# A GRU with residual on one core: the r and m products with the state as standing operand in four column tiles, turned by one 256-column transpose; z as before; the mixing done by scans

### What does this kernel compute?

```python
def step(h, x_t):
    fused = sigmoid(concatenate([x_t, h], -1) @ w_W + w_b)
    r, z = split(fused, 2, axis=-1)          # each 8 x 512
    m = x_t @ wx_W + wx_b + r * (h @ wh_W + wh_b)
    h_new = z * h + (1.0 - z) * tanh(m)
    return h_new, h_new
out = x + scan(step, h0, x over time)
```

### What was edited?

The products of z keep their form. Those of r and m swap operands: the 24 columns of the three h parts of one chunk are loaded as weights into one of four column tiles of the array (32 columns each), and 256 columns of weights (128 of r, 128 of m) move past it. There are 4 chunks x 3 weight parts x 4 tiles = 48 such instructions, and 48 of z with 24 moving columns. The results lie with the batch on partitions, so one VectorE transpose over 256 columns (in blocks of 32x32) turns r and m together, from PSUM into PSUM, beside a slot with the addend. r and m of all channels are then each summed by one instruction; the multiplication of m's sum by r with the addition of the x part, and the mixing of h, become scans over interleaved arrays; h is kept in triples for that, its parts side by side. ScalarE copies h into a compact tile that the z products read. GpSimd no longer multiplies z with h. The instructions of a step no longer interleave the two halves as before. The 48 products of x with the weights are spread over 15 of 16 steps. Inputs, weights and output are ordered anew on the host.

```diff
-    R, Z, M = range(GATES)
+    R, M, Z = range(GATES)
...
+    S = STEPS - 1
+    TILES = P // Q
+    RM = 2 * P
...
-    X_PLAN = [x_list[X_PER_STEP * s:X_PER_STEP * (s + 1)] for s in range(STEPS)]
+    X_FROM = [-(-len(x_list) * s // (STEPS - 1)) for s in range(STEPS)] + [len(x_list)]
+    X_PLAN = [x_list[X_FROM[s]:X_FROM[s + 1]] for s in range(STEPS)]
...
+    PITCH = B + Q
+    SLOTS = PARTS + 1
+    TRI = 3
+    REGION = HB * TRI
+    HALF = PARTS * REGION + 2
...
+        h = sb("h", [P, STEPS, HALVES, HALF], F32)
...
+        pre_z = sb("pre_z", [P, HALVES, HC, B], F32)
+        m_by = sb("m_by", [P, HALVES, HB, 2], F32)
+        m_add = sb("m_add", [P, HALVES, HB, 2], F32)
+        m_pre = sb("m_pre", [P, HALVES, HB, 2], F32)
+        h_by = sb("h_by", [P, HALVES, HB, TRI], F32)
+        h_moving = sb("h_moving", [P, HALVES, HC, PARTS * B], BF16)
...
-        X_BANK = GATES * HALVES
-        def bank(o, g):
-            return GATES * o + g
-        def slots(o, g):
-            return ps[:, bank(o, g), 0:HC * SLOTS * B].rearrange("p (c s b) -> p c s b", c=HC, s=SLOTS)
-        h_bf = h[:, :, :, :, :].bitcast(BF16)
-        def h_half(part, s, o):
-            return h[:, part, s, HC * o:HC * (o + 1), :]
-        def h_half_top(part, s, o):
-            return h_bf[:, part, s, HC * o:HC * (o + 1), 1::2]
-        def cb(ap):
-            return ap.rearrange("p (c b) -> p c b", c=HC)
+        RM_BANK, R_TERMS, M_TERMS, Z_BANK, X_BANK = 0, 1, 2, 3, 5
+        def terms(g):
+            return ps[:, R_TERMS + g, 0:KC * PITCH].rearrange("p (c w) -> p c w", w=PITCH)
+        def mid(part, s, o):
+            at = 1 + part * REGION
+            return h[:, s, o, at:at + REGION].rearrange("p (i w) -> p i w", w=TRI)[:, :, 1]
+        h_bf = h[:, :, :, :].bitcast(BF16)
+        def mid_top(part, s, o):
+            at = 2 * (1 + part * REGION)
+            return h_bf[:, s, o, at:at + 2 * REGION].rearrange("p (i w) -> p i w", w=2 * TRI)[:, :, 3]
+        def parts_of(s, k):
+            o, ci = divmod(k, HC)
+            at = 2 * (1 + TRI * ci + 1) + 1
+            step = 2 * TRI * HC
+            return h_bf[:, s, o, at:at + step * (PARTS * B - 1) + 1:step]
+        def by_chunk(a, slot):
+            return a[:, :, :, slot].rearrange("p o (b c) -> p o c b", c=HC)
+        def both_parts_of(s, o):
+            at = 2 * (1 + 1) + 1
+            step = 2 * TRI
+            return h_bf[:, s, o, at:at + step * (PARTS * HB - 1) + 1:step].rearrange("p (i c) -> p c i", c=HC)
+        def z_slots(o):
+            return ps[:, Z_BANK + o, 0:HC * SLOTS * B].rearrange("p (c s b) -> p c s b", c=HC, s=SLOTS)
...
+            def rm_products(ks, s):
+                for k in ks:
+                    for part in range(PARTS):
+                        for j in range(TILES):
+                            mm = pe.matmul(ps[Q * j:Q * j + PARTS * B, RM_BANK, 0:RM],
+                                           parts_of(s - 1 if s else S, k),
+                                           wh[:, part, k, j * RM:(j + 1) * RM],
+                                           start=(k == 0 and part == 0),
+                                           stop=(k == KC - 1 and part == PARTS - 1),
+                                           tile_position=(0, Q * j))
+                return mm
+            def z_products(o):
+                for ci in range(HC):
+                    col = 2 * D + (HC * o + ci) * P
+                    for k in range(KC):
                         for part in range(PARTS):
-                            mm = pe.matmul(ps[:, bank(o, g), ci * SLOTS * B:(ci * SLOTS + PARTS) * B],
-                                           wh[:, part, k, col:col + P], h_bf[:, :, s - 1 if s else STEPS - 1, k, 1::2],
+                            mm = pe.matmul(ps[:, Z_BANK + o, ci * SLOTS * B:(ci * SLOTS + PARTS) * B],
+                                           wh[:, part, k, col:col + P], h_moving[:, k // HC, k % HC, :],
                                            start=(ci == 0 and k == 0 and part == 0),
...
             def step(t0, s):
                 nxt = held(pe, t0 + (s + 1))
                 pe.wait_ge(h_ready[0], nxt)
-                pe.wait_ge(refilled[0], nxt)
-                products(0, R, ALL, FIRST, s)
-                products(0, Z, ALL, FIRST, s)
-                products(0, M, ALL, FIRST, s)
-                pe.wait_ge(refilled[1], nxt)
-                products(1, R, ALL, FIRST, s)
-                products(1, Z, range(1), FIRST, s)
+                rm_products(range(HC), s)
                 pe.wait_ge(h_ready[1], nxt)
-                for g in range(GATES):
-                    products(0, g, ALL, SECOND, s).then_inc(product[0][g], 1)
-                products(1, Z, range(1, HC), FIRST, s)
-                products(1, M, ALL, FIRST, s)
-                for g in range(GATES):
-                    products(1, g, ALL, SECOND, s).then_inc(product[1][g], 1)
+                rm_products(range(HC, KC), s).then_inc(rm_done, 1)
+                pe.wait_ge(h_moved, nxt)
+                pe.wait_ge(xz_placed, nxt)
+                for o in range(HALVES):
+                    z_products(o).then_inc(z_done[o], 1)
...
+            def place_xr(which, s):
+                act.activation(terms(R)[:, :, 0:B], xg[:, which, s, R].rearrange("p a c b -> p (a c) b"), ACT.Copy)\
+                    .then_inc(xr_placed, 1)
+            def place_xz(which, s):
+                dst = ps[:, Z_BANK:Z_BANK + HALVES, 0:HC * SLOTS * B] \
+                    .rearrange("p o (c s b) -> p o c s b", c=HC, s=SLOTS)[:, :, :, PARTS, :]
+                src = xg[:, which, s, Z].rearrange("p a (o c) b -> p (a o) c b", c=HC)
+                act.activation(dst, src, ACT.Copy).then_inc(xz_placed, 1)
+            def update(o, nxt):
+                act.wait_ge(z_summed[o], nxt)
+                act.activation(h_by[:, o, :, 2].rearrange("p (b c) -> p c b", c=HC), pre_z[:, o, :, :], ACT.Sigmoid)\
+                    .then_inc(z_ready[o], 1)
+            def new(o, s, nxt):
+                act.wait_ge(m_pre_ready[o], nxt)
+                n_twice = h[:, s - 1 if s else S, o, 1:1 + REGION].rearrange("p (i w) -> p i w", w=TRI)[:, :, 0::2]
+                act.activation(n_twice, m_pre[:, o, :, 1].unsqueeze(2).to_broadcast([P, HB, 2]), ACT.Tanh)\
+                    .then_inc(tanh_ready[o], 1)
+            def move_h(o, s, count):
+                act.wait_ge(h_ready[o], count)
+                return act.activation(h_moving[:, o, :, :], both_parts_of(s, o), ACT.Copy)
             def step(t0, s, this, other, unit0, last):
                 nxt = held(act, t0 + (s + 1))
-                if s == 0:
-                    empty(UNITS - 1, this, unit0 - UNITS)
+                act.wait_ge(r_summed, nxt)
+                act.activation(by_chunk(m_by, 1), pre_r[:, :, :].rearrange("p (o c) b -> p o c b", c=HC), ACT.Sigmoid)\
+                    .then_inc(r_ready, 1)
+                update(0, nxt)
+                new(0, s, nxt)
+                update(1, nxt)
+                new(1, s, nxt)
+                if s < S:
+                    place_xr(this, s + 1)
+                    place_xz(this, s + 1)
                 elif not last:
-                    for u in X_ENDS[s - 1]:
+                    place_xr(other, 0)
+                    place_xz(other, 0)
+                if s < S or not last:
+                    nxt2 = held(act, t0 + (s + 2))
+                    move_h(0, s, nxt2)
+                    move_h(1, s, nxt2).then_inc(h_moved, 1)
+                if not last:
+                    for u in X_ENDS[s]:
                         empty(u, other, unit0)
-                for o in range(HALVES):
-                    act.wait_ge(pre_ready[o][R], nxt)
-                    act.activation(r_gate[:, o, :], pre[:, o, R, :], ACT.Sigmoid).then_inc(r_ready[o], 1)
-                    act.wait_ge(pre_ready[o][Z], nxt)
-                    act.activation(z_gate[:, o, :], pre[:, o, Z, :], ACT.Sigmoid).then_inc(z_ready[o], 1)
-                    act.activation(one_minus_z[:, o, :], pre[:, o, Z, :], ACT.Sigmoid, scale=-1.0)\
-                        .then_inc(omz_ready[o], 1)
-                    if s == 0 and o == 0:
-                        act.wait_ge(xg_ready, unit0)
-                    act.wait_ge(m_pre_ready[o], nxt)
-                    act.activation(n_tanh[:, o, :], m_pre[:, o, :], ACT.Tanh).then_inc(tanh_ready[o], 1)
-                    if not (last and s == STEPS - 1):
-                        refill(o, xg[:, this, s])
-            act.wait_ge(bias_loaded, 3 * 16)
-            act.activation(n_tanh[:, 0, 0:KC], bias_h[:, :], ACT.Sigmoid)
-            for o in range(HALVES):
-                cm = bias_h[:, HC * o:HC * (o + 1)].unsqueeze(2).to_broadcast([P, HC, B])
-                last_cm = act.activation(slots(o, M)[:, :, PARTS, :], cm, ACT.Copy)
-            last_cm.then_inc(cm_placed, 1)
+                    if s == S - 1:
```

(194 more changed lines are left out.)

127 lines of the change are left out of this document (35 added, 92 removed).

### Where does the old version spend its time?

The page is one execution under the profiler, slowest core; times in us unless marked ns, Lnnn a source line. Parts: engine busy times, 40 slices in busy tenths (PEclk is TensorE's granted clock), DMA queues, the critical chain, the costliest instruction groups (busy, mean ns, idle before and its releaser), DMA issues.

```text
span 2353.8 us, 181864 instructions
## 1 busy us (share of the span) xinstructions
PE 2293.2 (97%) x76800; PEld 2273.5 (97%) x76800; DVE 1506.0 (64%) x8208; ACT 1017.0 (43%) x5528; POOL 474.9 (20%) x2117
## 2 busy tenths in 40 slices
PE   5999999999999999999999999999999999999988
PEld 5999999999999999999999999999999999999987
DVE  4666666666666666666666666666666666666666
ACT  4444444444444444444444444444444444444433
POOL 0212122122122222221222222222222212222111
PEclk8999999999999999999999999999999999999985
DMA  4210000000000000000000000000000000000000
GB/s 166 72 26 9 9 9 9 4 9 9 9 9 4 9 9 9 9 9 4 9 9 9 9 4 9 9 9 9 9 4 9 9 9 9 4 9 9 9 9 9
DMA packets 37292, 33.16 MB, mean 14 GB/s; under 512 B 1856, under 2 KB 34624, under 8 KB 36672
## 3 DMA queue, kind: packets, MB, share of 16 engines
q1 hardware_dynamic: 36672, 23.10, 3.2%
HBM read 14.70 MB, written 8.39 MB: 10 GB/s over the span
## 4 chain that ended last, share of the span: by engine, by line
PE 94%; DVE 3%; issue 1%; ACT 0%; DMA 0%; SPq 0%; DVEq 0%
PE ps L203 77%; PE ps L191 17%; DVE h L380 1%; DVE zn L364 1%; DVE h L370 0%; DVE h L375 0%; DMA wx<-in_wx_W 0%; DVE m_pre L358 0%; DVE pre L345 0%; ACT n_tanh L297 0%; DVE m_terms L353 0%; SPq L161 0%; ACT wh L313 0%; ACT xg L276 0%; SPq L162 0%
## 5 line engine op out<-in xcount | busy, mean ns | idle before, releaser
L203 PEld LDWEIGHTS ps<-h,wh 128*128 128x128 bf16 x73728 | 1948.3, 96 | 51.8 <-issue 21.7
L203 PE MATMUL ps<-h,wh 128*128 128x24 bf16 x73728 | 1960.6, 174 | 32.6 <-DVE h L380 14.8
L345 DVE TENSOR_REDUCE pre<-ps 128x16 f32<-128x64 f32 x2048 | 456.5, 223 | 509.0 <-PE ps L203 468.8
L289 ACT ACTIVATE r_gate<-pre 128x16 f32<-128x16 f32 x1024 | 221.0, 216 | 829.4 <-DVE pre L345 776.2
L463 POOL TENSOR_TENSOR zh<-z_gate,h 128x16 f32<-128x16 f32 x1024 | 226.9, 222 | 1576.3 <-ACT z_gate L291 1576.3
L191 PE MATMUL ps<-x_sb,wx 128*128 (+1 forms) x3072 | 486.2, 297 | 22.7 <-DMA wx<-in_wx_W 20.2
L191 PEld LDWEIGHTS ps<-x_sb,wx 128*128 128x128 f32 x3072 | 399.0, 199 | 23.1 <-issue 20.2
L297 ACT ACTIVATE n_tanh<-m_pre 128x16 f32<-128x16 f32 x1024 | 220.6, 215 | 286.5 <-DVE m_pre L358 286.5
L358 DVE TENSOR_REDUCE m_pre<-m_terms 128x16 f32<-128x80 f32 x1024 | 305.6, 298 | 17.9 <-issue 0.3
L364 DVE TENSOR_TENSOR zn<-one_minus_z,n_tanh 128x16 f32<-128x16 f32 x1024 | 179.3, 175 | 183.8 <-ACT n_tanh L297 183.8
L291 ACT ACTIVATE z_gate<-pre 128x16 f32<-128x16 f32 x1024 | 221.0, 216 | 170.2 <-DVE pre L345 125.5
(11 more groups left out here) (12 smaller groups left out, 9.9 us busy)
## 6 DMA issues: line engine op xcount, KB each, us to landing
x_sb<-in_x SPq DMA_DIRECT2D x32, 256.0 KB, 3.7
out_h<-y SPq DMA_DIRECT2D x32, 256.0 KB, 2.6
wh_rest<-in_w_W SPq DMA_DIRECT2D x4, 512.0 KB, 7.4
wx<-in_w_W SPq DMA_DIRECT2D x4, 512.0 KB, 7.3
wh_rest<-in_wh_W SPq DMA_DIRECT2D x4, 256.0 KB, 8.7
wx<-in_wx_W SPq DMA_DIRECT2D x4, 256.0 KB, 7.9
h<-in_h SPq DMA_DIRECT2D x1, 16.0 KB, 1.8
bias_x<-in_w_b SPq DMA_DIRECT2D x1, 4.0 KB, 1.9
```

Source lines behind the costliest of these rows:

```text
L203: mm = pe.matmul(ps[:, bank(o, g), ci * SLOTS * B:(ci * SLOTS + PARTS) * B], wh[:, part, k, col:col + P], h_bf[:, :, s - 1 if s else STEPS ...
L289: act.activation(r_gate[:, o, :], pre[:, o, R, :], ACT.Sigmoid).then_inc(r_ready[o], 1)
L345: dve.tensor_reduce(cb(pre[:, o, g, :]), slots(o, g).rearrange("p c s b -> p c b s"), AX.X, ALU.add).then_inc(pre_ready[o][g], 1)
```

### How long did it take before?

| what | before |
|---|---|
| median time | 2375.87 us |
| the profiled execution's own time | 2355.67 us |
| its span in the profile | 2353.8 us |
| PE, matmul | 2293.2 us busy (97%), 76800 instructions |
| PEld, weight load | 2273.5 us busy (97%) |
| DVE | 1506.0 us busy (64%), 8208 instructions |
| ACT | 1017.0 us busy (43%), 5528 instructions |
| POOL | 474.9 us busy (20%), 2117 instructions |
| chain that ended last | PE 94%, DVE 3%, issue 1% |
| granted TensorE clock, mean | 0.961 of 2.4 GHz |
| r sigmoid on ACT, 128x16 | 216 ns |
| tanh on ACT, 128x16 | 215 ns |

### What was predicted before the run?

TensorE was taken to bound the kernel before, a loop through VectorE the one after: 2.4 us vector plus TensorE's part, likeliest 4.15 us a step against 4.38. Savings of 118 and 20 us gave 2240 us, range 2090 to 2440.

### Did it help?

Run time went down by 11.8%.

The kernel after takes 2093.24 us (median of 4 runs, 2091.61 to 2094.25), the kernel before 2373.11 us in the same comparison: a ratio of 0.8818, with a 95% interval of 0.8792 to 0.8845. It is 280 us or 11.8% faster. The profiled executions lie 263.9 us apart (spans of 2353.8 and 2089.9 us).

What follows compares the result with a forecast made beforehand.

Steps and rivals of the forecast that it cites:

- TensorE bounds the kernel before, and after the change a loop through VectorE sets the step: Whole step: before, 144 products issue in 3.78 us of 4.38; after, dependent VectorE work with TensorE's r and m products.
- The vector part of the loop, 2.4 us: From the end of r and m products through transpose, sums and mixes to the first half of h: 2.4 us.
- a wait for tanh: In the vector part, before the mix of h: 0.1 us allowed.
- The TensorE part, 1.7 to 2.2 us: r and m products in the loop: 0.1 us to start, 1.4 to 1.9 for twelve groups, 0.2 to drain.
- The likeliest step of 4.15 us: Vector and TensorE parts sum to 4.1 to 4.6 us less a little overlap, likeliest 4.15, against 4.38.
- Steadier supply of instructions, 20 us: Whole run: stalls of instruction supply shrink a little with 96 matmuls a step in place of 144, worth 20 us.
- The sum: Whole kernel: 512 steps save 0.23 us each, 118 us, plus 20 us from instruction supply; 2240 us predicted.
- The way to the other side, tiles that don't overlap: 4100 us: r and m products take 5.1 us of a 7.8 us step; kernel 4100 us; chance of slower by over 0.5% 0.19.

### Why the prediction had the direction and the mechanism right and the size wrong

The main cause of the measured outcome: the kernel before was bound by TensorE, 144 products in 3.78 us and, with the products with x, a step of 4.38 us; the kernel after does r and m in twelve groups of four column tiles that run side by side, 0.11 us a group, and its step is the loop through VectorE, 3.96 us (1.64 us of TensorE with start and drain, 2.32 us of VectorE with the sigmoid of r and the tanh on ScalarE). One of the new products costs TensorE no less than one of the old, 27 ns against 26; but 48 of them do the work of 96. That the tiles overlap is what it stands on: with all 48 r and m products in one tile each takes 0.11 us by itself and the kernel 4099.37 us instead of 2093.24. That the new step isn't merely "fewer products" is shown by the old kernel with 96 products a step (2206.55 us) and with 48 (2160.57 us, 4.08 us a step): its own vector sequence stood right behind its products and would have held it there. The new vector sequence together with the new products lies 67 us below the latter. What the new sequence is worth by itself, with the old products, was not tested.

Step by step:

- **TensorE bounds the kernel before, and after the change a loop through VectorE sets the step.** Right. With x products or without them a step of the kernel after takes 3.96 or 3.98 us, and two transposes in place of one, 0.08 us more between transpose and first sum, cost 36 us. One part of it was put in the wrong place: the sigmoids were said to lie beside this loop, but the scan for m starts 0.03 us after the end of r's sigmoid. VectorE does other sums meanwhile, so this cost little if anything.
- **The vector part of the loop, 2.4 us.** Near: it measured 2.32, but 0.08 us are 41 us over 512 steps. The 0.1 us allowed as a wait for tanh is the term that was too large: VectorE did the second half's sum and scan in that time and had no wait to show. The transpose was estimated at 420 ns and took 465, the sum of 128 columns 290 and took 292. That dependent instructions follow at their full length and independent ones sooner held for the new ones too: the two sums are 292 and 283 ns long and start 0.21 us apart. The Trainium skill, page "Perfetto Trace Analysis", section "Optimizing Scalar/DVE Operations", says that about half of the fixed part of a profiled length overlaps with the next instruction. This trace agrees that part of it does: 0.08 us of the first sum's 0.292 lie behind the start of the second.
- **The TensorE part, 1.7 to 2.2 us.** Wrong in size, and this is the step that failed most: the part took 1.64 us, less than the lowest value allowed. The prediction gave 110 to 160 ns to a group of four tiles, since nothing before showed how well they overlap; they overlap in full, 110 ns for four and 110 ns for one. The twelve groups took 1.52 us with the drain of the last, where 1.4 to 1.9 and another 0.2 for the drain had been added up. The likeliest step of 4.15 us left 1.75 us for this part, so 0.11 us a step, 56 us in all, were missing here. The Trainium skill, page "TensorE: Matmul & The Clock Gate", Part 3, section "The mechanism", says that products in different tiles start some 4 ns apart and a pack lasts hardly longer than one; by that a group would have been put at the low end, and the trace agrees: four neighbouring products start within 0.01 us, and the next four 0.11 us after them. The TensorE and the vector part together put the step at 4.15 us where it is 3.96: 0.19 x 512 = 97 us too little saved.
- **Steadier supply of instructions, 20 us.** Mis-sized. The time outside regular steps fell from 111 to 62 us, 49 us. 41 of these are single steps within the blocks of 16 that were longer than the rest before (42 us in 104 steps) and hardly occur after (1 us); the remainder are shorter block ends and an earlier start. The trace of the kernel before has 45 waits of the weight load for nothing that the profile shows, 21.7 us, against 2 such waits of 3.2 us for the new r and m loads. That they are waits for instructions is likely and not shown. The granted clock has little part: away from the first and last block it was 0.97 to 0.98 before and 0.99 after.
- **The sum.** 118 + 20 = 138 us saved were predicted; the spans show 97 + 29 more, 264 us. The medians lie a further 16 us apart, mostly because the profiled run of the kernel before was 17 us shorter than its median. So the saving was 280 us, about twice what was predicted. The range of 2090 to 2440 us held the time of 2093.24 us by 3 us only.
- **The way to the other side, tiles that don't overlap: 4100 us.** It didn't happen, and its price was right: with all r and m products in one tile the kernel took 4099.37 us.

One theory of the experiments fell too. From the dependences of the second half alone I expected the old vector loop to be 3.5 us; it is 4.1 (4.08 us a step with 48 products), because the second half's sums are queued behind the first half's mixing, and that waits for ScalarE.

### What carries over to other kernels?

A state of few columns (24 here) as the standing operand in four column tiles, with the weights moving, does four products in the time of one, if neighbouring instructions go to different tiles: tile by tile the same products took 2.69 us instead of 1.52. Before taking products off a TensorE that is full, measure the loop hidden behind them by leaving a part of them out; here the old vector sequence would have stopped the gain at 4.1 us a step. Once a recurrence is bound by such a loop, each 0.1 us added to the chain costs 51 us over 512 steps, so merged wide instructions pay; TensorE's products pay only where they stand in the loop. With half the moving columns in the r and m products a step was 0.37 us shorter; without the products with x it was no shorter at all.

### What did the runs show of the hardware that was not expected?

- With the r and m products ordered tile by tile, in runs of six of one column tile, 48 products took 2.69 us. Served strictly in order, with 0.11 us for each that follows one of its own tile, eight runs of six would need at least 8 x 5 x 0.11 = 4.4 us. So TensorE works ahead in another tile. The Trainium skill, page "TensorE: Matmul & The Clock Gate", Part 3, section "The mechanism", describes matmuls as a strict order in start and end; here the measurement decides, and it says otherwise for the starts when tiles come in blocks. Whether the ends keep their order was not measured.
- The old kernel with 48 products a step ran at a mean granted clock of 0.509, the one with 96 at 0.839, the full one at 0.961. In the first two TensorE's weight loads waited for h 1021 and 790 times in 512 steps, in the full one 40 times. The step of the first was nevertheless the shortest, since TensorE's part in its loop is 0.38 us.
- In the last block of the kernel before, which has no products with x, TensorE waited 0.50 us for h in the steps shown, the granted clock was 0.53, near the lower level of 1.2 GHz, and a step took 4.42 us:

```profile
2285.00:2348.00 63.00, 56.73 (x2040) 55.27 (x2037) 40.47 (x227) 23.79 (x141) 12.42 (x57) 0.53 0.02 5
...
2303.88 3.92 PEld L203 LDWEIGHTS ps<-h,wh 128*128 128x128 bf16 x144 [0.50 <-DVE h L380]
2308.30 3.92 PEld L203 LDWEIGHTS ps<-h,wh 128*128 128x128 bf16 x144 [0.50 <-DVE h L380]
```

The first line is a stretch (length, busy us of PE, PEld, DVE, ACT and POOL, granted clock, DMA), the others the timeline of its weight loads. 144 products of 24 columns issue in 3.92 us at half the clock and in 3.78 at the full one: the array's clock is not what paces them. The float32 products with x, of 128 columns, do follow it: six of their weight loads take 0.75 us in the kernel before and 1.36 us in the one with 48 products a step, where the granted clock is 0.50 in that stretch.
